# Layer 1 expert loop: the order of GpSimd's output adds and its weight subtract

## The diff under test

In every pass of layer 1 the two adds by index of chunk n are put ahead of the subtract for chunk n+2. Layer 0 has no such adds and stays as it was.

```diff
                     if n + 2 <= chunks:
                         g.wait_ge(turned, 1 + n + 1)
                         pick(n + 2)
+                    if layer:
+                        add(n)
                     if n + 2 < chunks:
                         g.wait_ge(w_lo[1], 1 + n + 2)
                         low(n % 2, n + 3)
-                    if layer:
-                        add(n)
                 if layer:
                     g.wait_ge(y_out[1], chunks // 2 * 16 * nt)
```

## What the kernel has to compute

```python
def _L1_ffn_ref(x, Wg, bg, W1, b1, W2, b2):          # D = 256, H = 1024, E = 8, TOP_K = 2
    xf = x.reshape(-1, D)
    gate_logits = xf @ Wg + bg
    top_w, top_i = jax.lax.top_k(gate_logits, TOP_K)
    top_w = jax.nn.softmax(top_w, axis=-1)
    w_dense = jnp.sum(jax.nn.one_hot(top_i, E, dtype=xf.dtype) * top_w[..., None], axis=1)
    out = jnp.zeros_like(xf)
    for e in range(E):
        h = jax.nn.gelu(xf @ W1[e] + b1[e], approximate=False)
        out = out + w_dense[:, e:e + 1] * (h @ W2[e] + b2[e])
    return out.reshape(B, L, D)
...
x = x + _L1_ffn_ref(_layernorm(x, axis=-1)[None], ...)[0]
```

## Baseline

| | |
|---|---|
| median of 3 runs | 2445.91 us |
| the profiled execution: its time / its span | 2442.55 us / 2440.6 us |
| TensorE busy over the span | 1891.2 us (77%) |
| VectorE busy | 1647.2 us (67%) |
| GpSimd busy | 1433.9 us (59%) |
| ScalarE busy | 1063.7 us (44%) |
| TensorE clock granted, mean of the run | 0.871 |
| a first weight's load (1024 KB) from issue to landing, median | 5.2 us |

### Profiler output for the unedited kernel

How to read it: one execution, slowest core, us unless ns; L and a number is a source line. 1 busy time by engine, 2 the same in 40 slices (tenths; PEclk the granted TensorE clock), 3 DMA queues, 4 the chain that set the end, 5 groups by cost and what they waited for, 6 DMA issues and landing times. The chain is left out here.

```text
span 2440.6 us, 41581 instructions
## 1 busy us (share of the span) xinstructions
PE 1891.2 (77%) x10138; PEld 1494.0 (61%) x10138; DVE 1647.2 (67%) x3661; ACT 1063.7 (44%) x2308; POOL 1433.9 (59%) x1227
## 2 busy tenths in 40 slices
PE   1899977777777798599908876666666655999998
PEld 0577643343434488599907754444444455999998
DVE  8999865555555423488766766666666657887886
ACT  5688700000000033265533345555555532666665
POOL 0466467777777500255451157777777603999997
PEclk9999978877787698599959988988988857999999
DMA  4000133333333400467510023333333534777776
GB/s 151 1 1 1 50 102 105 105 104 105 105 105 104 79 0 28 158 216 245 192 54 23 22 75 107 108 108 108 107 109 109 100 118 149 238 240 234 236 237 172
DMA packets 106550, 281.43 MB, mean 115 GB/s; under 512 B 24436, under 2 KB 61048, under 8 KB 93336
## 3 DMA queue, kind: packets, MB, share of 16 engines
q0 software_dynamic: 58832, 135.84, 21.2%
q1 hardware_dynamic: 36656, 133.37, 15.7%
q10 hardware_dynamic: 11032, 11.90, 1.4%
HBM read 250.04 MB, written 30.98 MB: 115 GB/s over the span
## 5 line engine op out<-in xcount | busy, mean ns | idle before, releaser
L881 PE MATMUL p_part<-edge_rows,one_hot 128*128 128x256 f32 x1664 | 611.1, 483 | 300.4 <-DVE one_hot L731 131.8
L881 PEld LDWEIGHTS p_part<-edge_rows,one_hot 128*128 128x128 f32 x1664 | 318.8, 224 | 555.5 <-DVE one_hot L731 221.5
L652 POOL DMA_INDIRECT edge_rows<-xn_d,gather_idx x416 | 393.4, 946 | 151.0 <-issue 122.4
L652 POOL DMA_INDIRECT edge_rows<-xj_d,gather_idx x416 | 394.3, 948 | 136.6 <-issue 115.1
L780 DVE TENSOR_TENSOR node_sums<-node_sums,p_part 128x256 f32 x416 | 175.0, 421 | 201.3 <-PE p_part L881 199.2
L660 ACT ACTIVATE gather_idx<-sorted_edges 128x4 int32 (+1 forms) x214 | 42.7, 201 | 509.0 <-PE p_part L881 480.6
L1361 POOL TENSOR_TENSOR w_lo_e<-w_raw_early,w_hi_e 128x2048 fp32r<-128x2048 f32 x46 | 213.1, 4632 | 79.4 <-DVE w_lo_e L1415 78.7
L672 ACT ACTIVATE att<-a_rows,edge_rows 128x128 f32 x416 | 161.1, 399 | 210.7 <-DMA edge_rows<-xj_d,gather_idx 209.5
L731 DVE SCALAR_TENSOR_TENSOR one_hot<-iota_row,sorted_edges,att 128x128 f32<-128x128 f32 x416 | 144.5, 348 | 148.4 <-ACT att L672 137.5
L1367 POOL DMA_INDIRECT rows_e<-xn_d,slot_node x100 | 129.2, 1292 | 177.7 <-issue 171.8
L1337 ACT ACTIVATE p_H_e<-p_H_e,bias_e 128x256 f32<-128x256 f32 x384 | 155.9, 444 | 155.7 <-PE p_H_e L1453 155.7
(11 more groups left out here) (360 smaller groups left out, 4170.9 us busy)
## 6 DMA issues: line engine op xcount, KB each, us to landing
w_raw_early<-in_f_w SPq DMA_DIRECT2D x78, 1024.0 KB, 5.2
w_raw_e<-in_f_w SPq DMA_DIRECT2D x24, 1024.0 KB, 4.8
edge_rows<-xn_d,gather_idx POOLq DMA_INDIRECT x416, 2.7
edge_rows<-xj_d,gather_idx POOLq DMA_INDIRECT x416, 2.8
bias_e<-in_f_b SPq DMA_DIRECT2D x50, 132.0 KB, 2.3
xn_d<-x_normed SPq DMA_DIRECT2D x10, 640.0 KB, 3.2
y_d<-out_rows_e ACTq DMA_DIRECT2D x16, 256.0 KB, 3.1
out<-x_res SPq DMA_DIRECT2D x1, 3328.0 KB, 11.4
```

The lines of the kernel that those rows point to most:

```text
L652: g.indirect_dma_start(out=rows[:, s, :], out_offset=None, in_=table, in_offset=bass.IndirectOffsetOnAxis(ap=idx[:, s // QT, s % QT:s % QT ...
L881: nc.tensor.matmul(part[s % 4][0:P, 0:D], hot[:, s, :], rows[:, s, 0:D], start=True, stop=True).then_inc(summed, 1)
```

## Forecast, written ahead of the run

The prediction took TensorE to set the pace where the change acts, busy 60.00 of 60 us. The swap adds no work, TensorE still does not wait and the tail is the same, so the sum is 0 us: 2444 us, range 2437 to 2454.

## Measured

Slower: a run takes 1.4% more time than it did.

| | before | after |
|---|---|---|
| median | 2443.95 us (4 runs, 2438.32 to 2446.36) | 2477.14 us (4 runs, 2474.51 to 2483.02) |
| ratio, 95% interval | | 1.0142 [1.0116, 1.0169] |
| the profiled execution: span | 2440.6 us | 2481.1 us |
| mean granted TensorE clock | 0.871 | 0.868 |

The change costs 33 us. The kernel before has a fourth run here (2442.0 us), which moves its median. The profiled execution after was the slowest of its four. It comes to GpSimd's first subtract of layer 1 4.5 us later than the one before (2056.60 against 2052.07 us), ahead of anything that the change touches; the rest of the longer span arises in the loop.

A forecast was written before the change was run, and what follows sets the result against it.

The forecast's parts named there:

- TensorE paces the stage, so GpSimd can only cost.: Where the change acts, TensorE is busy 60.00 of 60 us; GpSimd gains nothing by waiting less, costing only if TensorE's needs come late.
- GpSimd has slack, as it is busy for 54.31 of 60 us.: In the same 60 us stretch GpSimd is busy for 54.31 us; its pass was taken to have slack, of no stated size.
- Moving the adds up makes no new wait, because the scaled output rows are ready by then.: Adds of chunk m: their scaled rows are done at 2198.13 us, before GpSimd gets there at 2198.89; no new wait.
- The subtract ends 3.7 us later, TensorE's slack shrinks from 5.0 to 1.3 us, and the sum is 0.: GpSimd's subtract ends about 2207.3 instead of 2203.55; TensorE reads that low part at 2208.57, so does not wait: 0 us.
- The next first weight's load still comes in time.: Load released by GpSimd's subtract starts 3.7 us later, lands at 2212.6; ScalarE reads it about 2216.8.
- The rival: the overlap makes GpSimd's pass grow by up to 1.1 us, 2478 us.: GpSimd's and VectorE's subtracts overlap about 1.1 us; if they hold each other up, 30 passes end at about 2478 us; slower 0.10.
- A chance of only 0.10 for slower.: Whole kernel: chance 0.10 of slower by over 0.5%, against 0.86 for within 0.5% and 0.04 for faster.

## Afterwards

### Why the prediction was wrong

The prediction said 2444 us, no change, and gave 2478 us as the strongest way to slower, with a chance of 0.10 for slower by over 0.5%. Measured were 2477.14 us against 2443.95, ratio 1.0142 [1.0116, 1.0169].

**The main cause.** Putting the adds ahead moved the end of GpSimd's subtract into the time of VectorE's subtract for W2 (each makes the low part of one of the two weights). Both read two operands from SBUF, and VectorE's did not get on while GpSimd's ran: it took 3.98 instead of 2.28 us. GpSimd's next gather, which came while VectorE was still at it, took 2.88 us where a free one takes 1.0. That closes a loop of 12.79 us per chunk between the two engines, against the 11.65 us per chunk at which TensorE had paced the stage; 30 of the 32 passes have a subtract, and 30 times 1.14 us are 34 us. Evidence: with GpSimd's changed order kept and only VectorE's subtract cut from 2048 to 256 columns, the kernel took 2443.02 us; cut to 1536 columns it took 2460.86 us, where the loop's arithmetic gave 2461; the same cut to 256 in the old order changed nothing (2441.16 us).

That VectorE was shut out, and not merely slowed, is seen from its ends. In the changed kernel its subtract began 1.82 us before the end of GpSimd's in the steady loop (2196.79 against 2198.61) and 0.37 us early in the loop (2082.93 against 2083.30), and both times it ended 2.16 us after that end.

- *TensorE paces the stage, so GpSimd can only cost.* Right for the kernel before: it is busy for 60.00 of 60 us, and making VectorE lighter gave nothing.
- *GpSimd has slack, as it is busy for 54.31 of 60 us.* There was less than that number suggests. Nearly all of its idle time was the 0.17 to 0.31 us ahead of each instruction. With VectorE's subtract cut to 256 columns in the old order, when no gather was held, GpSimd waited 0.61 or 0.94 us per pass for ScalarE; that was its slack, and in the kernel before the held gathers had used it up. The prediction never gave it a size.
- *Moving the adds up makes no new wait, because the scaled output rows are ready by then.* After the change GpSimd's adds follow its gathers by 0.30 us, save in the first pass of the loop, where it waited 9.71 us for these rows. But this was right only because the gathers ahead were held. With VectorE's subtract cut to 256 columns and the gathers free, the adds waited about 1 us per pass for the rows.
- *The subtract ends 3.7 us later, TensorE's slack shrinks from 5.0 to 1.3 us, and the sum is 0.* This step failed. It shifted the subtract with all other durations held fixed, then counted only the distance to TensorE's next product. The distance that mattered was the one to VectorE's subtract, which was ready to start before GpSimd's had ended. The prediction had this overlap in view, at 1.1 us, but filed it as the unlikely case and put its cost at nothing in the sum. In the steady loop it was 1.82 us and cost 1.14 us per pass.
- *The next first weight's load still comes in time.* No engine was seen waiting for it, neither before nor after.
- *The rival: the overlap makes GpSimd's pass grow by up to 1.1 us, 2478 us.* This was the true course, but its price was near the mark by luck. It had assumed the growth to be the overlap itself; in truth the growth is the length of the loop less TensorE's 11.65 us, and that came to 1.14 us.
- *A chance of only 0.10 for slower.* The trace before already showed the two engines coupled. In the passes below the first gather took 1.56 or 1.89 us where the second took 0.98 or 0.99, and ended each time 0.88 us after VectorE's subtract (which ran from 2194.42 to 2196.70, and from 2206.23 to 2208.52). Asking why two equal instructions differ in length would have put the chance far higher.

Those passes of the kernel before, timelines of GpSimd and VectorE:
```profile
2196.02 1.56 POOL L1367 DMA_INDIRECT rows_e<-xn_d,slot_node  x1 [0.30 <-issue]
2197.89 0.98 POOL L1367 DMA_INDIRECT rows_e<-xn_d,slot_node  x1 [0.30 <-issue]
...
2207.51 1.89 POOL L1367 DMA_INDIRECT rows_e<-xn_d,slot_node  x1 [0.31 <-ACT w_hi_e L1317]
```
```profile
2194.42 2.28 DVE L1415 TENSOR_TENSOR w_lo_e<-w_raw_early,w_hi_e 128x2048 fp32r<-128x2048 f32 x1
```
Ahead of the loop the trace before even holds the collision itself, once. GpSimd's subtract ends at 2056.61, VectorE's takes 4.03 us and ends 2.17 us after that, and the gather behind takes 2.83 us:
```profile
2052.07 4.54 POOL L1361 TENSOR_TENSOR w_lo_e<-w_raw_early,w_hi_e 128x2048 fp32r<-128x2048 f32 x1
```
```profile
2054.75 4.03 DVE L1415 TENSOR_TENSOR w_lo_e<-w_raw_early,w_hi_e 128x2048 fp32r<-128x2048 f32 x1
```

The Trainium skill, page "SBUF — State Buffer", section "Who interferes with whom", says that a VectorE instruction with two SBUF inputs contends with a GpSimd instruction that reads SBUF, and that the one that comes second waits until the first is done. This case's traces agree: VectorE's subtract ended 2.16 us after GpSimd's, while VectorE's subtracts with one operand in PSUM, which in the changed kernel ran beside GpSimd's subtract too (as at 2193.53), took 692 ns both before and after.

Rivals. That TensorE starves for late gathers looked good, as it waited for rows in nearly every chunk after the change. With four row buffers and gathers a chunk earlier those waits went and the time stayed at 2477.09 us. Two attempts to part the subtracts by moving work decided nothing. With one add ahead and one behind, the kernel took 2489.62 us: from 2100 to 2400 us, VectorE's subtract held the add behind in 12 of 23 passes (3.44 to 3.69 us instead of 1.6), and in 8 GpSimd waited until an add just issued had landed. With VectorE's subtract behind its bias adds it took 2504.42 us: the subtract kept its 2.29 us but then held up adds and gathers. How the loops of these two kernels close was not taken apart.

### What to carry to other kernels

When an instruction is moved on one engine, lay its new interval over the instructions of every engine it can exclude, not only over the consumer of its result; an overlap that is priced as possible should be treated as the main case until a trace shows that such a pair runs together undisturbed. Equal instructions of unequal length are the sign of such a coupling, and the time by which they end after another engine's instruction names the partner. To test a collision, make one of the two shorter where it stands, with the same cut in the old order as control: moving one of them made new waits twice.

### What the runs showed of the hardware

A gather by index on GpSimd is held by VectorE's subtract of two SBUF operands. It took 1.0 us free, 2.88 us when issued 1.99 us before the end of that subtract, 2.35 us with the subtract cut to 1536 columns, and in each case ended close to 0.9 us after VectorE. An add by index issued 0.6 us before the subtract began, as in the kernel before (2205.64 against 2206.23), kept its 1.56 us and left VectorE's 2.29 us alone. An add issued after the subtract had begun was held like a gather, but ended later behind it: it took 2.79 us and ended 1.50 us after the subtract where VectorE's subtract had been moved behind its bias adds, and 3.44 us and 1.44 us where one add stood ahead of GpSimd's subtract and one behind.

The state locks itself in. After the change VectorE's subtracts took, in order (timeline of VectorE; one of 4.06 us, at 2059.24, is ahead of these, where the kernel before has its 4.03 us too):
```profile
2071.11 2.28 DVE L1415 TENSOR_TENSOR w_lo_e<-w_raw_e,w_hi_e 128x2048 fp32r<-128x2048 f32 x1
...
2082.93 2.53 DVE L1415 TENSOR_TENSOR w_lo_e<-w_raw_early,w_hi_e 128x2048 fp32r<-128x2048 f32 x1
...
2094.40 3.89 DVE L1415 TENSOR_TENSOR w_lo_e<-w_raw_e,w_hi_e 128x2048 fp32r<-128x2048 f32 x1
...
2107.12 4.00 DVE L1415 TENSOR_TENSOR w_lo_e<-w_raw_early,w_hi_e 128x2048 fp32r<-128x2048 f32 x1
```
The first overlap in the loop was 0.37 us (GpSimd's subtract ended at 2083.30), and two passes later the full loop stood. The gather behind that first overlap already took 2.88 us, so GpSimd's next subtract ended 12.83 us later (2096.13), while VectorE's began only 11.47 us later, and the overlap grew to 1.73 us. Two subtracts that meet by a little are enough to hold the gather in full.
